# A skewed Toeplitz load read from 16 padded copies of a row instead of two

**Profile.** The page is one execution under the profiler, slowest core; times in us unless marked ns, Lnnn a source line. Parts: engine busy times, 40 slices in busy tenths (PEclk is TensorE's granted clock), DMA queues, the critical chain, the costliest instruction groups (busy, mean ns, idle before and its releaser), DMA issues.

```text
span 1828.5 us, 44315 instructions
## 1 busy us (share of the span) xinstructions
PE 1719.5 (94%) x12164; PEld 1691.2 (92%) x12164; DVE 1291.0 (71%) x3538; ACT 977.4 (53%) x2965; POOL 747.2 (41%) x1538
## 2 busy tenths in 40 slices
PE   2999999999999999999999999999999999999998
PEld 1999999999999999999999999999999999999998
DVE  6677776777766777767777767777667767677774
ACT  2555555555555555555555555555555555555553
POOL 5434433444344344344344434433434443443430
PEclk9999999999999999999999999999999999999999
DMA  2354554545455545545545454554554555455553
GB/s 79 118 173 158 180 169 168 179 157 179 158 178 172 165 171 169 175 161 177 171 166 178 160 178 174 164 179 163 173 176 163 176 166 173 161 177 170 167 178 127
DMA packets 72103, 302.83 MB, mean 166 GB/s; under 512 B 5513, under 2 KB 39322, under 8 KB 39450
## 3 DMA queue, kind: packets, MB, share of 16 engines
q1 hardware_dynamic: 72090, 302.67, 50.0%
HBM read 167.90 MB, written 134.75 MB: 166 GB/s over the span
## 4 chain that ended last, share of the span: by engine, by line
DMA 47%; PE 39%; DVE 7%; issue 4%; ACT 2%; SPq 2%; DVEq 0%; POOL 0%; ACTq 0%; POOLq 0%
DMA x<-in_x 31%; PE ps_y L793 29%; DMA out<-x 16%; PE ps_split L819 7%; PE ps_state L864 3%; DVE x L755 2%; DVE toeplitz_proj_k L685 1%; SPq L316 1%; ACT toeplitz_proj_k L487 1%; DVE red L570 1%; ACT state L521 1%; PE ps_split L811 0%; DVE lam_s L679 0%; DVE lam_f L677 0%; SPq L342 0%
## 5 line engine op out<-in xcount | busy, mean ns | idle before, releaser
L793 PE MATMUL ps_y<-readout_decay,state 128*128 128x384 f32 (+1 forms) x2688 | 659.2, 353 | 3.0 <-DVE state L748 2.9
L292 POOL TENSOR_TENSOR readout_decay<-fold,lam_s 128x128 fp32r<-128x128 f32 x254 | 98.2, 409 | 947.4 <-PE ps_y L793 947.4
L521 ACT ACTIVATE state<-ps_state 128x128 fp32r<-128x128 f32 x896 | 247.7, 276 | 384.7 <-PE ps_state L864 375.3
L755 DVE COPY_PREDICATED x<-mask,ps_y 128x256 f32<-128x256 uint8 x1024 | 450.2, 440 | 0.4 <-issue 0.4
L793 PEld LDWEIGHTS ps_y<-readout_decay,state 128*128 128x128 f32 x2688 | 423.4, 191 | 4.0 <-DVE state L748 4.0
L748 DVE TENSOR_TENSOR state<-ps_state,state 128x128 fp32r<-128x128 f32 x896 | 260.3, 291 | 223.9 <-ACT state L521 222.7
L515 ACT ACTIVATE state_t<-ps_y 128x128 f32<-128x128 f32 x896 | 248.4, 277 | 240.0 <-PE ps_y L793 240.0
L819 PE MATMUL ps_split<-ident,x 128*128 128x128 f32 x2048 | 293.9, 276 | 71.6 <-DMA x<-in_x 67.2
L819 PEld LDWEIGHTS ps_split<-ident,x 128*128 128x128 f32 x2048 | 241.8, 142 | 95.7 <-issue 80.0
L864 PE MATMUL ps_state<-ident,state_t 128*128 128x128 f32 x896 | 247.0, 276 | 1.5 <-ACT state_t L515 1.5
L793 PE MATMUL ps_y<-toeplitz_proj_k,u0hi 128*128 128x256 f32 (+2 forms) x1024 | 235.9, 313 | 5.6 <-issue 5.6
(11 more groups left out here) (144 smaller groups left out, 2610.5 us busy)
## 6 DMA issues: line engine op xcount, KB each, us to landing
x<-in_x SPq DMA_DIRECT2D x128, 1024.0 KB, 9.4
out<-x SPq DMA_DIRECT2D x127, 1024.0 KB
toeplitz_proj_k<-k_pad SPq DMA_DIRECT2D x256, 128.0 KB
k_pad<-toeplitz_proj_k SPq DMA_DIRECT2D x128, 4.0 KB
out<-x SPq DMA_DIRECT2D x1, 640.0 KB
out<-x SPq DMA_DIRECT2D x3, 128.0 KB
c_in<-in_L_cond_C SPq DMA_DIRECT2D x1, 64.0 KB
e_in<-in_L_cond_log_A_real SPq DMA_DIRECT2D x1, 32.0 KB
```

Of the source, the lines that this page charges most:

```text
L292: eng.tensor_tensor(QL[:, r, i, NQ:NQ + P].rearrange("p (a m) -> p a m", a=2), m, v[:, i, :, :], ALU.mult).then_inc(gen_ready, 1)
L521: eng.activation(S[:, pn % 4, 0, :], ps_state[pn % 2][:, 0:P], ACT.Copy).then_inc(s_hi, 1)
L755: eng.copy_predicated(x_sb[channel_place][:, cols], mask[:, cols], ps_y[number % 4][:, 0:CH]).then_inc(y_out, 1)
L793: ins = eng.matmul(dst, lhs[i == 2], rhs[i == 1], start=first and i == 0, stop=i == 2, skip_group_check=True)
```

**Timings so far.**

- median of 3 runs: 1827.32 us (1826.22 to 1827.46)
- profiled execution, span: 1828.5 us
- TensorE matmul busy: 1719.5 us, 94%
- VectorE / ScalarE / GpSimd busy: 1291.0 / 977.4 / 747.2 us
- moved by DMA: 302.83 MB in 72103 packets, 166 GB/s over the span
- load of x: 128 issues of 1024 KB, median 9.4 us from issue to landing
- skewed load: 256 issues of 128 KB
- row store: 128 issues of 4 KB

**Computes.**

```python
Cs = Cc * (jnp.exp(dtA) - 1.0) / A
K = 2.0 * jnp.einsum('hn,hnl->hl', Cs, jnp.exp(P)).real
...
u_m = u * mask[:, None, :]
kernel = _get_kernel(log_dt, C, log_A_real, A_imag, Lq)
n = 2 * Lq
k_f = jnp.fft.rfft(kernel, n=n)
u_f = jnp.fft.rfft(u_m, n=n)
y = jnp.fft.irfft(u_f * k_f, n=n)[..., :Lq]
y = y + u_m * D[:, None]
return y * mask[:, None, :]
...
x = x + _L0_cond_ref(x, itok_B_8_3872, ...)
```

**Change tried.** The row buffer in DRAM holds 16 padded copies of the row instead of two. The row store writes all 16, reading from 16 partitions. The skewed load reads 8 partitions from each copy, where before it read 64 from each, so its outermost dimension is 16. The padding is zeroed by one DMA instead of two.

```diff
-PAD_WRITES = 32
+PAD_WRITES = 16
+K_COPIES = 16
...
-        k_pad = nc.dram_tensor("k_pad", [UNROLL, 2, 2, P + CH], F32, kind="Internal")
+        k_pad = nc.dram_tensor("k_pad", [UNROLL, K_COPIES, 2, P + CH], F32, kind="Internal")
...
-            for copy in range(2):
-                eng.dma_start(k_pad[:, copy, :, 0:P], zero[0:UNROLL, :, :]).then_inc(written, 16)
+            eng.dma_start(k_pad[:, :, :, 0:P].rearrange("r c i n -> (r c) i n"),
+                          zero[0:UNROLL * K_COPIES, :, :]).then_inc(written, 16)
             eng.wait_ge(written, PAD_WRITES)

             def store_k(r, group):

                 eng.wait_ge(splits, group + (SPLIT_CREDIT + 1))
                 eng.dma_start(k_pad[r, :, :, P:P + CH],
-                              TPK[0:2, r, :, CH + 2 * P:].bitcast(F32)).then_inc(k_written, 16)
+                              TPK[0:K_COPIES, r, :, CH + 2 * P:].bitcast(F32)).then_inc(k_written, 16)

             def load_toeplitz(h, r):

                 eng.wait_ge(k_written, h * 16 + 16)
                 row = k_pad[r, :, :, :]
+                run = P // K_COPIES
                 for i in range(2):
                     skewed = bass.AP(row.tensor, row.offset + (i * (P + CH) + P),
-                                     [[2 * (P + CH) - N, 2], [-1, N], [1, CH]])
+                                     [[2 * (P + CH) - run, K_COPIES], [-1, run], [1, CH]])
                     eng.dma_start(T_of(r, i).bitcast(F32), skewed).then_inc(t_loaded[r], 16)
```

**Predicted.** TensorE was taken to set the pace, with transfers holding 47% of the chain that ended last. 1827.3 - 67.2 us of waits for x = 1760.1, plus 1 us for new waits: 1761 us, range 1753 to 1777.

**After the run.** The edit saved 4.7% of the run time.

| | before | after |
|---|---|---|
| median | 1826.93 us (1826.22 to 1827.46, 4 runs) | 1741.3 us (1741.18 to 1741.97, 4 runs) |
| profiled execution, span | 1828.5 us | 1739.5 us |

The ratio is 0.9533 (95% interval 0.952 to 0.9547): 4.7% faster, 86 us by the medians and 89.0 us by the spans. The two differ because the profiled execution of the kernel before was some 3 us longer than its median one: in every run the time is 1.7 to 1.8 us above the span, and 1826.93 us would be a span of 1825.2. The forecast was 1761 us, in a range of 1753 to 1777 us. The direction and the cause held; the gain is nearly a third larger than forecast.

The account below looks back on a forecast made before the run.

Parts of the forecast that it names:

- the cause: Skewed load: two DMA engines hold all 256 Toeplitz packets of 1 KB, because the pattern's outermost dimension is 2.
- the slices in which one tenth of the engines is busy at 47 to 57 GB/s: DMA rows, end of a two-channel stretch: read as two engines carrying 256 KB in about 13.8 us, 19 GB/s.
- compared bytes per engine with TensorE's 13.4 us per channel: DMA per channel: with 16 copies every engine needs about 7.8 us, against 13.4 us of TensorE work.
- TensorE's 67.2 us of waiting for x would go: TensorE before the transposes: its 64 waits for the load of x, 67.2 us in all, disappear.
- the 1 us that the forecast added for new waits: VectorE and ScalarE: 1 us left for small new waits, giving 1761 us.
- the load would land some 3 us before it is wanted: Load of x, each channel: lands in 5 to 6 us, some 3 us before it is wanted.
- the sum: Whole kernel: 1827.3 - 67.2 = 1760.1 us, taking off only TensorE's waits for x.
- The forecast's cross-check: Whole kernel: 1761 us equals TensorE's busy time plus the start of about 42 us.
- The risk that was named: Load and larger store stay on two engines: 0.7 us more per each of 64 waits, about 1872 us; slower 0.03.

**Why the forecast had the cause right and the gain too small.**

**Main cause: the skewed load left two DMA engines and went to sixteen.** With only that pattern put back to an outermost dimension of 2, and the 16 copies and the larger row store kept, the kernel took 1839.8 us against 1741.3; with two copies and the small row store but a load on 16 engines it took 1741.7 us. Before, by an estimate, two engines carried 64 KB of store, 128 KB of Toeplitz rows and 64 KB of x per channel; from the issue of the store to the landing of the load (905.16 to 919.16 us) that is 256 KB in 14.0 us, or 19 GB/s. With one more skewed load, 64 KB more on each, 320 KB took 17.3 us, about the same rate. So the load of x took 9.4 us to land, and 5.5 us after the change. The forecast read this off the slices in which one tenth of the engines is busy at 47 to 57 GB/s, and it holds.

**What set the time before was a path that took two steps, not the average load.** The forecast compared bytes per engine with TensorE's 13.4 us per channel. That served for all 16 engines; for two it hides how the loss arises. In the kernel before:

```profile
905.16 0.35 SPq L350 DMA_DIRECT2D out<-x  x1
...
909.65 0.35 SPq L342 DMA_DIRECT2D x<-in_x  x1
...
917.78 0.35 SPq L350 DMA_DIRECT2D out<-x  x1
...
919.28 1.09 PE L819 MATMUL ps_split<-ident,x 128*128 128x128 f32 x8 [1.37 <-DMA x<-in_x]
...
932.55 1.04 PE L819 MATMUL ps_split<-ident,x 128*128 128x128 f32 x8
...
932.90 0.35 SPq L350 DMA_DIRECT2D out<-x  x1
```

Store issued to transposes begun: 14.12 us. Next step without a wait: 13.27 us. Then the next store: 0.35 us. That is 27.74 us for two channels, where two undisturbed steps take 2 x 13.23 us = 26.46. TensorE waits in every second channel only: during the wait (917.91 to 919.28 us) the store of the channel just finished, issued at 917.78, is already on its way, and that gives the next load a head start. With only every fourth channel's skewed load on 16 engines, the average on the two fullest engines was a tenth lower (by estimate 230 instead of 258 KB), and still 64 waits remained, at 1809.8 us.

**That TensorE's 67.2 us of waiting for x would go: right.** The wait on x is gone from the list, and no new wait came; the 1 us that the forecast added for new waits was not needed. That the load would land some 3 us before it is wanted is right too: one load issued at 889.11 us lands 5.5 us later by the median, at 894.6, and the transposes that read it start at 897.45.

**The step that failed: the sum took 67.2 us of idle time for all that the waits cost.** By the spans the change saved 89.0 us (85.6 by the medians). The other 21.8 us are two terms:

1. *The start, 5.0 us.* TensorE's wait for the first Toeplitz matrix, marked only "issue", fell from 5.6 to 0.6 us. It stood in the same list as the 67.2 us and was passed over. With only the first two channels' loads on two engines the kernel took 1746.7 us, 5.4 above the changed one.
2. *16.8 us that the page counted as busy TensorE.* TensorE's busy time fell from 1719.5 to 1702.5 us although the work is the same: one matmul takes as long as before (353 ns on average for the state products in both kernels, 276 and 274 ns for the transposes of x). Matmuls overlap, and the busy time is the stretch that they cover together; a wait breaks the overlap, and the same matmuls cover more. Behind a wait, and without one:

```profile
917.55 0.36 PE L793 MATMUL ps_y<-toeplitz_proj_k,u2lo 128*128 128x256 f32 x1
919.28 1.09 PE L819 MATMUL ps_split<-ident,x 128*128 128x128 f32 x8 [1.37 <-DMA x<-in_x]
920.13 0.77 PE L793 MATMUL ps_y<-readout_decay,state 128*128 128x384 f32 x3
```

```profile
897.25 0.37 PE L795 MATMUL ps_y<-toeplitz_proj_k,u0lo 128*128 128x256 f32 x1
897.45 1.04 PE L821 MATMUL ps_split<-ident,x 128*128 128x128 f32 x8
898.24 0.77 PE L795 MATMUL ps_y<-readout_decay,state 128*128 128x384 f32 x3
```

The first three lines are of the kernel before, the others of the changed one. From start to start the wait takes 1.73 us instead of 0.20, so it costs 1.53 us and is shown as 1.37: the idle time begins only when the last matmul has drained. The eight transposes behind it then hold the next matmul back by 0.85 instead of 0.79 us. Over the whole span, channel by channel against the changed kernel: from start to start the 64 waits cost 77.3 us where 67.2 are shown (10.1 more), the slower restart behind them 3.4 us, and small delays elsewhere in the steps 3.0 us. The steady part is thus 83.7 us; the first step, with the wait at the start, is 5.4 us shorter, and both together are the 89.0 us up to rounding.

What remains of the span above 1739.5 us, once the idle time on x and the longer wait at the start are taken off, goes with the waits and not with their length (the last two kernels have no wait on x):

| kernel | waits on x | idle on x, us | rest, us |
|---|---|---|---|
| before | 64 | 67.2 | 16.8 |
| two-engine load, rest as changed | 62 | 76.4 | 17.0 |
| skewed load on 16 engines in one channel of four | 64 | 43.5 | 18.6 |
| four copies, load on four engines | 0 | 0 | 0.4 |
| skewed loads of the first two channels on two engines | 0 | 0 | 0.4 |

That is 0.26 to 0.29 us per wait. No run had a number of waits between 0 and 62 at full clock, so that it is proportional to their number is not shown; it rests on the start-to-start times and on the two kernels without waits.

The forecast's cross-check, TensorE's busy time plus a start of about 42 us, could not catch this, as it took the busy time for fixed. A hint was in the idle time of the weight loads of the same transposes (the number behind the bar is the busy time, then the mean of one in ns, then the idle time before them; the first two lines are of the kernel before):

```profile
L819 PE MATMUL ps_split<-ident,x 128*128 128x128 f32 x2048 | 293.9, 276 | 71.6 <-DMA x<-in_x 67.2
L819 PEld LDWEIGHTS ps_split<-ident,x 128*128 128x128 f32 x2048 | 241.8, 142 | 95.7 <-issue 80.0
...
L821 PE MATMUL ps_split<-ident,x 128*128 128x128 f32 x2048 | 289.8, 274 | 4.2 <-POOL u0lo L422 3.6
L821 PEld LDWEIGHTS ps_split<-ident,x 128*128 128x128 f32 x2048 | 244.5, 142 | 14.4 <-POOL u0lo L422 4.4
```

It fell by 81.3 us, which with the 5.0 us of the start makes 86.3, within 3 us of the 89.0. But the 14.4 us that remain were known only after the change; before it, the page said no more than that the waits may cost up to 24.1 us more than the matmuls' idle time shows.

**The risk that was named, a load that stays on two engines in spite of the new pattern, did not occur.** With the load on two engines, the large row store and the 16 copies together were 0.65% slower than the kernel before (0.48 to 0.82%); which of them costs this is open. Next to a load on 16 engines they cost nothing that can be seen: 1741.3 against 1741.7 us with the small store and two copies.

**What to carry to other kernels.**

When a transfer of some size lands late while the DMA row shows one tenth of the engines busy, look for another DMA whose outermost dimension is small, and count the small packets to see on how many engines it runs; the late transfer is the victim, not the cause. Price a wait of TensorE from the start of the matmul before it to the start of the one after, against the same pair of a step that didn't wait, since the idle time of the page was too small here, by 0.16 us a wait at the gap itself and by 0.26 us with what followed. And price every row of the list of waits, the one marked "issue" at the start too.

**What the hardware showed that was not expected.**

TensorE's clock survived the waits for x of the kernel before (at most 1.5 us each, mean granted clock 1.000), but not those of the kernel with one more skewed load of 128 KB per channel on the two engines (93 waits, up to 4.8 us, 2110.1 us in all). Around one wait of 4.00 us there (columns: window, length, busy time of PE, PEld, DVE, ACT and POOL, granted clock, DMA share, GB/s):

```profile
876.00:880.00 4.00, 0.03 (x1) 0.00 (x0) 0.68 (x3) 0.22 (x1) 3.68 (x6) 0.93 0.68 276
880.00:882.00 2.00, 1.97 (x9) 1.98 (x10) 0.20 (x1) 0.60 (x1) 0.34 (x2) 0.50 0.13 54
882.00:884.00 2.00, 2.00 (x12) 2.00 (x12) 1.19 (x2) 0.88 (x3) 0.00 (x0) 0.78 0.12 42
884.00:886.00 2.00, 2.00 (x16) 1.96 (x15) 1.61 (x6) 1.03 (x5) 0.00 (x0) 1.00 0.09 33
```

After the idle stretch the granted clock is 0.50, which is 1.2 GHz, and 9 matmuls start in 2 us; at 1.00 (2.4 GHz) 16 do. Over that execution the mean was 0.947, and TensorE's busy time rose from 1719.5 to 1816.7 us. Its span was 368.8 us above that of the changed kernel; 254.1 us of this are idle time on x and at the start, and how the other 114.7 divide between the clock, the breaks in the overlap and the rest was not measured. The Trainium skill, "TensorE: Matmul & The Clock Gate", section "What's actually happening", says that an idle array falls back to half its clock and regains it by activity; these rows agree.
